# Top-k attention: the scores between two halves of the turning products, the join scaled on ScalarE, no constant products on TensorE

## The diff under test

The join is scaled on ScalarE by two products, one for each tile, instead of one VectorE product; VectorE only signals that the reciprocal is there. ScalarE does it in its loop after it has moved the next batch's scores and before it counts tile 1. On PE, the 24 turning products are cut into two halves, with two of the three score products of tile 1 between them and the third behind them. The three constant products are left out.

```diff
-                def means(b, par, made):
-                    for t in range(2):
-                        pe.wait_ge(probs_ready[t], b + 1)
-                    pe.wait_ge(join_ready, b + 1)
+                def means(b, par, made, tiles):
+                    if 0 in tiles:
+                        for t in range(2):
+                            pe.wait_ge(probs_ready[t], b + 1)
+                        pe.wait_ge(join_ready, b * 2 + 2)
...
-                def keep_clock(b):
-                    pe.wait_ge(cm_moved, b + 1)
-                    for _ in range(3):
-                        pe.matmul(k.bank(7, 0, H * DA), k.ident[:, :], wkm[:, :, :].rearrange("p h a -> p (h a)"),
-                                  start=True, stop=True)
-
                 def body(i, par, b):
                     coming = i * 32 + 32 if par == 0 else i * 32 + 64
                     if ahead(b, 1):
                         scores(b + 1, 0, 1 - par, coming)
+                    made = (b + 2) if ahead(b, 1) else NB
                     if since(b, 2):
-                        means(b - 2, par, (b + 2) if ahead(b, 1) else NB)
+                        means(b - 2, par, made, range(KT // 2))
                     if ahead(b, 1):
-                        scores(b + 1, 1, 1 - par, coming)
+                        scores(b + 1, 1, 1 - par, coming, range(2))
+                    if since(b, 2):
+                        means(b - 2, par, made, range(KT // 2, KT))
+                    if ahead(b, 1):
+                        scores(b + 1, 1, 1 - par, coming, range(2, 3))
                     if since(b, 2):
                         context_means(b - 2, par, i * 32)
                     if ahead(b, 2):
                         queries(b + 2, par)
-                    if since(b, 2):
-                        keep_clock(b - 2)
...
+                def joins(b, par):
+                    act.wait_ge(rc_ready, b + 1)
+                    if since(b, 2):
+                        act.wait_ge(am_ready, b - 1)
+                    for t in range(2):
+                        act.mul(joinn[:, par, t, :], join[:, :], rc[:, par, t:t + 1]).then_inc(join_ready, 1)
...
                     if ahead(b, 1):
                         move_scores(b + 1, 0, 1 - par)
+                    if since(b, 1):
+                        joins(b - 1, 1 - par)
                     count(b, 1, par)
...
                 def finish(b, par):
                     dve.wait_ge(sum_done, b + 1)
                     own(dve.reciprocal(rc[:, par, :], totals[:, par, :, 0]))
-
-                    if since(b, 2):
-                        dve.wait_ge(am_ready, b - 1)
-                    dve.tensor_tensor(joinn[:, par, :, :], bcast(join[:, :].rearrange("p (a t) -> p a t", a=1), 1, 2),
-                                      bcast(rc[:, par, :].rearrange("p (a t) -> p a t", t=1), 2, S),
-                                      ALU.mult).then_inc(join_ready, 1)
+                    dve.sem_inc(rc_ready, 1)
```

More of the change, by code:

```diff
@@ L1754, in top_k_attention @@
                  "count_in1", "exp_done", "decided", "sum_done", "probs_ready0", "probs_ready1", "join_ready", "am_ready",
-                 "am_moved", "cm_ready", "cm_moved", "own_s", "exact_s", "pool_turns", "sp_turns", "masked", "negated")
+                 "am_moved", "cm_ready", "cm_moved", "own_s", "exact_s", "pool_turns", "sp_turns", "masked", "negated", "rc_ready")
         with signals(nc, *names) as (join_in, ones_set, heads_split, ctx_t_in0, ctx_t_in1, ctx_r_in0, ctx_r_in1,
@@ L1759, in top_k_attention @@
                                      am_moved, cm_ready, cm_moved, own_s, exact_s, pool_turns,
-                                     sp_turns, masked, negated), nc.Block() as block:
+                                     sp_turns, masked, negated, rc_ready), nc.Block() as block:
             ctx_t_in, ctx_r_in, count_in = (ctx_t_in0, ctx_t_in1), (ctx_r_in0, ctx_r_in1), (count_in0, count_in1)
@@ L1841, in queries, with scores @@
                     mm.then_inc(qp_ready, 1)
[L1843 to L1848, removed]
+                def scores(b, t, par, loaded, chunks=range(3)):
+                    if 0 in chunks:
+                        pe.wait_ge(ctx_t_in[par], loaded)
+                        pe.wait_ge(qp_moved, b + 1)
+                        if since(b, 1):
+                            pe.wait_ge(scores_moved, b * 2 + (t - 1))
+                    for c in chunks:
                         mm = pe.matmul(k.bank(3 * t + c, 0, K3, p1=R), qp[:, par, t * R:(t + 1) * R],
                                        cx.t[:, par, c * K3:(c + 1) * K3], start=True, stop=True)
-                    mm.then_inc(scores_ready, 1)
-                def means(b, par, made):
-                    for t in range(2):
-                        pe.wait_ge(probs_ready[t], b + 1)
-                    pe.wait_ge(join_ready, b + 1)
[L1858 to L1861, removed]
+                    if 2 in chunks:
+                        mm.then_inc(scores_ready, 1)
+                def means(b, par, made, tiles):
[3 more added lines that the diff above has]
+                        pe.wait_ge(join_ready, b * 2 + 2)
+                        pe.wait_ge(qp_moved, made)
+                        if since(b, 1):
+                            pe.wait_ge(cm_moved, b)
+                    for n in tiles:
                         for t in range(2):
@@ L1865, in means @@
                                            stop=(t == 1))
-                    mm.then_inc(am_ready, 1)
+                    if KT - 1 in tiles:
+                        mm.then_inc(am_ready, 1)
                 def context_means(b, par, loaded):
@@ L1904, in _ @@
                 for b in (NB - 2, NB - 1):
-                    means(b, b % 2, NB)
+                    means(b, b % 2, NB, range(KT))
                     context_means(b, b % 2, NB // 2 * 32)
@@ L1974, in body @@
                         move_scores(b + 1, 0, 1 - par)
+                    if since(b, 1):
+                        joins(b - 1, 1 - par)
                     count(b, 1, par)
+                act.wait_ge(join_in, 16)
                 move_qp(0, 0)
@@ L1982, in _ @@
                 sums(NB - 1, 1)
+                joins(NB - 1, 1)
                 move_cm(NB - 2)
```

## The computation

```python
Q = (x_text @ Wq).reshape(Bb, Tt, H, DH)          # 32 x 56, 4 heads of 32
K = (x_vision @ Wk).reshape(Bb, Gg, H, DH)        # 1500 keys
scores = jnp.einsum('bthd,bghd->bhtg', Q, K) / np.sqrt(DH).astype(np.float32)
scores = jnp.where(vision_mask[:, None, None, :], scores, -jnp.inf)
topv, topi = jax.lax.top_k(scores, K_TOP)         # K_TOP = 32
probs = jax.nn.softmax(topv, axis=-1)
attn = jnp.zeros_like(scores).at[bi, hi, ti, topi].set(probs)
attn_mean = attn.mean(axis=1)                     # over the heads
V = x_vision @ Wv
c_t = jnp.einsum('btg,bgd->btd', attn_mean, V)
```

## Where the time went without the edit

| | |
|---|---|
| median of 3 runs (lowest to highest) | 5197.73 us (5191.28 to 5200.77) |
| the profiled execution's own time, and its span | 5190.14 us, 5188.2 us |
| mean granted PE clock of the span | 0.907 |
| busy in the span | PE 86%, VectorE (DVE) 53%, ScalarE (ACT) 40%, GpSimd (POOL) 14% |
| busy from 125 to 740 us | PE 563.16, VectorE 483.90, ScalarE 332.76, GpSimd 281.59 us |

### One profiled run, no edit

How to read it: one execution, slowest core, us unless ns; L and a number is a source line. 1 busy time by engine, 2 the same in 40 slices (tenths; PEclk the granted TensorE clock), 3 DMA queues, 4 the chain that set the end, 5 groups by cost and what they waited for, 6 DMA issues and landing times. The chain is left out here.

```text
span 5188.2 us, 79288 instructions
## 1 busy us (share of the span) xinstructions
PE 4455.3 (86%) x26434; PEld 3049.2 (59%) x26434; DVE 2758.4 (53%) x6286; ACT 2052.1 (40%) x3454; POOL 717.5 (14%) x667
## 2 busy tenths in 40 slices
PE   6998952698799979699899999999999877776798
PEld 2776741354577744355577777777777644443465
DVE  3788867223555522598455555555555445443543
ACT  3565520344434434421333333333333344444432
POOL 0444420000200000265000000000000011110200
PEclk7887865798899989899899999999999988888899
DMA  1221200010132211000100000000000000000154
GB/s 49 63 63 55 67 14 0 16 56 25 34 90 85 80 46 46 11 1 1 29 28 18 27 22 22 27 18 27 18 27 22 6 7 6 6 6 4 34 152 111
DMA packets 56522, 183.87 MB, mean 35 GB/s; under 512 B 19770, under 2 KB 21629, under 8 KB 56269
## 3 DMA queue, kind: packets, MB, share of 16 engines
q1 hardware_dynamic: 56397, 182.32, 12.2%
HBM read 181.03 MB, written 1.22 MB: 35 GB/s over the span
## 5 line engine op out<-in xcount | busy, mean ns | idle before, releaser
L824 PE MATMUL ps<-ctx_r,probs_t 125*128 125x97 f32 (+2 forms) x7680 | 872.8, 269 | 18.5 <-DVE probs_t L955 18.5
L792 PE MATMUL ps<-ctx_t,q_ctx 97*128 97x500 f32 (+2 forms) x1920 | 874.7, 592 | 8.7 <-ACT probs L895 4.7
L824 PEld LDWEIGHTS ps<-ctx_r,probs_t 125*128 125x128 f32 (+2 forms) x7680 | 841.0, 183 | 26.6 <-DVE probs_t L955 23.6
L945 DVE TENSOR_REDUCE max_parts<-ps 128x1 f32<-128x500 f32 (+2 forms) x960 | 649.9, 677 | 312.6 <-PE ps L792 292.3
L888 ACT COPY probs_t<-ps 125x512 f32<-125x512 f32 (+2 forms) x640 | 324.8, 554 | 1159.5 <-PE ps L805 1156.9
L805 PEld LDWEIGHTS ps<-ident,probs 128*125 128x125 f32 (+2 forms) x3840 | 467.6, 188 | 158.6 <-issue 158.6
L792 PEld LDWEIGHTS ps<-ctx_t,q_ctx 97*128 97x128 f32 (+2 forms) x1920 | 340.6, 183 | 374.7 <-issue 358.6
L895 ACT ACTIVATE probs<-ps,neg_max 128x1500 f32<-128x1500 f32 (+2 forms) x320 | 486.8, 1521 | 80.2 <-DVE neg_max L948 80.1
L805 PE MATMUL ps<-ident,probs 128*125 128x128 f32 (+2 forms) x3840 | 473.1, 273 | 0.0
L760 POOL TENSOR_TENSOR q_masked<-work,heads 128x224 f32<-128x224 f32 (+1 forms) x64 | 71.9, 1124 | 1776.8 <-PE ps L781 1776.6
L1161 ACT ACTIVATE hidden<-ps,expert_w 128x448 f32<-128x448 f32 x272 | 172.5, 634 | 238.8 <-PE ps L1132 215.8
(11 more groups left out here) (383 smaller groups left out, 6233.0 us busy)
## 6 DMA issues: line engine op xcount, KB each, us to landing
ctx_t<-in_ctx_t SPq DMA_DIRECT2D x128, 562.5 KB, 4.3
ctx_r<-in_ctx_r SPq DMA_DIRECT2D x128, 509.2 KB
gate_rows<-gates_l SPq DMA_DIRECT2D x16, 896.0 KB, 5.4
ctx_r<-in_ctx_r SPq DMA_DIRECT2D x128, 59.1 KB
expert_w<-in_L0f_e SPq DMA_DIRECT2D x9, 514.5 KB, 3.7
expert_w<-in_L1f_e SPq DMA_DIRECT2D x8, 514.5 KB, 3.8
enc_ff<-in_L2f_ff SPq DMA_DIRECT2D x4, 514.5 KB, 3.3
count_row<-totals SPq DMA_DIRECT2D x64, 0.4 KB, 1.9
```

Of the source, the lines that this page charges most:

```text
L792: pe.matmul(k.bank(c, 0, K3, p1=RT), qp[:, par, t * RT:(t + 1) * RT], cx.t[:, par, c * K3:(c + 1) * K3], start=True, stop=True).then_inc(s ...
L824: mm = pe.matmul(k.bank(SUM_BANK, 0, DA, p1=RT), pt[:, pb, kt, :], cx.r[:, cpar, kt, :], start=(kt == 0), stop=(kt == KT - 1))
L945: own(dve.tensor_reduce(mxp[:, pb, c:c + 1], k.bank(c, 0, K3, p1=RT), AX.X, ALU.max))
```

## Expected

VectorE was taken to pace the kernel from about 125 to 740 us. Removing the join's 50.8 us, less a guessed 12 us for half-clock stretches, gains 39 us: 5159 us, range 5138 to 5222.

## Timing with the edit

New time over old: 1.0363, so slower.

The changed kernel takes 5383.36 us (median of 4 runs, 5379.45 to 5389.28) against 5194.5 us before (4 runs): ratio 1.0363, 95% interval 1.035 to 1.0376. It is 189 us slower; the prediction was 5159 us, range 5138 to 5222 us.

A forecast was written before the change was run, and what follows sets the result against it.

The forecast's parts named there:

- PE, rid of 76 us of constant products, fits within VectorE's turn: 125 to 740 us: PE's remaining 486.7 us at mean clock 0.81 fit, on average, within VectorE's new 564 us.
- taking the products out should hurt: On PE: losing the dense constant products should harm its uneven granted clock; no separate size given.
- a guess of 12 us: Taken back from the 50.8 us, as half-clock stretches on PE would hold VectorE up sooner with less slack.
- cutting the run of turning products with dense scores should help: On PE: dense scores within the turning products should help the clock, after scores at half speed; no size given.
- The gain from the join: On VectorE, 125 to 740 us: 32 joins taken off, 50.8 us less 12, so 39 us gained.
- ScalarE's products: Two small products replacing the join, estimated at 0.2 us each and hidden, as ScalarE is busy 333 of 615 us.
- the join's length was a wait for GpSimd: On VectorE: the join lasts 1.69 us because it ends just when GpSimd's two-input product ends.
- The smaller rival: VectorE's next instruction waits for GpSimd in the join's place and nothing is gained; no chance of its own given.
- The prediction's main rival: PE's mean clock falls to 0.60, PE needs 657 us, kernel about 5240 us; no chance of its own, slower overall 0.19.
- Its formula: PE's time in the stretch as 486.7 x 0.81 over the new mean clock; 657 us at 0.60.
- 48 turning products: On PE: a run of this many was followed by scores at half speed, 5.30 us for one tile.
- follow one another without a gap: From about 125 to 740 us: VectorE's searches run back to back, so VectorE sets the pace.

## Review

### Why the prediction was wrong

It forecast 5159 us, faster, from taking the join off VectorE; the kernel takes 5383 us.

The main cause, shown by undoing one edit at a time: with the three constant products left out and the turning products cut into two halves (the split), PE falls to half clock and mostly stays there, and a turn then takes 27.2 us instead of about 17.7. With only the constant products put back into the changed kernel, the mean clock from 125 to 740 us goes from 0.53 to 0.80 and the time from 5383.36 to 5194.06 us. With only the split undone, they go to 0.72 and 5226.77 us (one run).

- **The prediction reckoned that PE, rid of 76 us of constant products, fits within VectorE's turn. This step failed.** It said that taking the products out should hurt, but its sum kept the mean clock at 0.81 and set only a guess of 12 us against it. Two things were missed. First, the products used time that PE does not get back: PE's next scores wait for ScalarE to move the scores of the batch before, and that copy stands behind the move of PE's own queries. Where the products were, PE now waits 1.74 us in every turn that no exact search disturbs. At full clock the changed kernel's turn on PE is 15.22 us (806.41 to 821.63 us), and with the products put back it is 15.25 us (166.00 to 181.25 us). Second, behind this wait the clock falls. Products at half speed follow in three of the four full-clock turn ends of the changed kernel that no exact search disturbed (about 170, 187 and 822 us), and in 18 of 25 where nothing but the products was taken out of the kernel before. In the kernel before they follow in none of 22, and with twelve products of 56 columns in the gap of the changed kernel in none of 16.
- **It reckoned that cutting the run of turning products with dense scores should help. This failed too.** It had read one fall of the clock at the end of that run, and took the run for the cause. With the constant products missing, the split costs 157 us: 5383.36 with it, 5226.77 with it undone. With only tile 1's three score products made whole again, between the halves, it is 5324.5 us (one run); PE then also waits 0.96 us in each turn for ScalarE's copy of the means, so how much the cut in the turning products costs by itself stays open. Even with the constant products in, the split costs 12 us (5194.06 against 5181.94).
- **Two causes that are worse together.** With the join on ScalarE throughout, the kernel takes 5181.94 us with neither of the two, 5194.06 with the split, 5226.77 with the constant products left out (one run), and 5383.36 with both: 12 and 45 us singly, 201 together. Without the split the clock falls but comes back within a turn or two. Products and split together left a turn in which the clock falls at its end and seldom returns: 27.2 us, all at half clock, eighteen times. The twelve products of 56 columns in the gap took the kernel from 5383.36 to 5273.1 us (one run), although PE has more to do: the filled gap keeps the clock up, and only the return is then slow.
- **The gain from the join, 50.8 us less the guess of 12, was mis-sized.** Moved alone, the join gains 13.5 us. The turn shortens by up to 1.25 us of the 1.6 us that the join took, 40 us over 32 turns, and much of this goes to turns in which VectorE waits for scores that PE made at half clock. ScalarE's products took 338 ns each, not 0.2 us. That the join's length was a wait for GpSimd is borne out by its own spread, 275 ns at the shortest and 1658 ns at the median. The Trainium skill, "SBUF — State Buffer", section "SBUF: two separate sides", says that a VectorE operation with two SBUF inputs and a GpSimd operation that reads SBUF exclude one another for a whole instruction; the trace agrees: a join from 419.40 us ended at 421.09, as GpSimd's product ended at 420.96. The smaller rival, that the next VectorE instruction would wait for GpSimd in the join's place, did not come true: with the join moved alone, a search started at 364.67 us and took its usual time while GpSimd's product ran from 362.44 to 365.79 us.
- **The prediction's main rival, a clock that falls without the constant products, had one of the two causes, at too mild a price.** It put the clock at 0.60 and the time at 5240 us, and said nothing of the split. Its formula with the measured 0.55 gives 486.7 x 0.81 / 0.55 = 717 us of PE work, and 720.0 us were measured; but PE also waits 70.4 us for ScalarE in that stretch, which the formula left out.
- **Two readings were off without changing the sum.** What the prediction calls 48 turning products are 24, each recorded as two. And VectorE's searches do not follow one another without a gap: it was busy 483.90 of the 615 us.

### What to carry to other kernels

Work that produces nothing may still hold something: before leaving it out, look at which wait will stand in its place, and at the granted clock just behind that wait. Where PE is near the limit at full clock, the slack has to be counted at half clock too, along the whole ring of waits and not from PE's busy time alone. Two parts of a change that cost 12 and 45 us when tried without each other cost 201 together, so parts that touch the same clock are tried together as well as singly.

### What the runs showed of the hardware

The clock fell behind PE waits of only 1.74 us (in 18 of 25 full-clock turn ends where only the constant products were left out), and in or right behind waits of 0.96 us (in all 17 turns that reached one at full clock, where tile 1's scores stood whole between the halves). In the kernel before it also fell with PE busy: 2.00 of 2.00 us in each window from 424 to 430 us, while the clock went from 1.00 to 0.50; the last wait before that, of 0.29 us, had ended at 421.43 us. The Trainium skill, "TensorE: Matmul & The Clock Gate", section "A second HAM failure mode: psum-queue depth-cycling", tells of a kernel whose PE idles briefly between groups of products often enough for the clock to swing between its two rates; the trace agrees for the 1.74 us wait, while the fall from 424 to 430 us came with no idle time right before it.

A half-clock turn can hold itself: 27.20 us twelve times in a row, PE busy for 25.46 us of each, with the same 5.34 us run of tile 0's scores, and no return. The same run did bring the clock back at other times, in the changed kernel too (the tile 0 run from 151.56 us was followed by turning products at full speed). Why it does so in one turn and not in the next was not settled by these runs.
